# Routed expert tiles: the w_lo quarters 2 and 3 made by VectorE instead of GpSimd

### Which function is being tuned?

```python
# x = x + L0_ffn(L0_cond(x)); x = x + L1_ffn(L1_cond(x))
def L1_ffn(x, Wr, W1, b1, W2, b2):            # H=256, M=1024, E=8, K=2
    probs = softmax(einsum('bsh,eh->bse', x, Wr))
    top_v, top_i = top_k(probs, 2); top_v /= sum(top_v)
    for e in range(8):
        w_e = sum(where(top_i == e, top_v, 0), -1)
        h = gelu(x @ W1[e].T + b1[e], exact)
        out += (h @ W2[e].T + b2[e]) * w_e[..., None]
```

### What does the change do?

In the routed stage VectorE makes all four `w_lo` quarters of the next tile, one behind each unit, and GpSimd makes none. The first routed tile's quarters (before the loop) are made as before. Other stages are untouched.

```diff
@@ VectorE, routed_step(t)
                     dve.tensor_tensor(h_lo[:, u, :], bank[u][:, :], h_hi[:, u, :].bitcast(F32), ALU.subtract).then_inc(moe_lo, 1)
                     if u == 1 and t < TILES - 1:
                         tokens_lo(t + 1, 1 - slot)
-                    if u < 2 and t < TILES - 1:
+                    if t < TILES - 1:
                         split_lo(W_MO + t + 1, 1 - slot, u)
                     if u == 1 and t:
                         results(t - 1)
@@ GpSimd
-            split_set(W_MO + 1, 1)
             pool.wait_ge(x1_out, 32)
             for t in range(TILES):
                 add_results(t)
-                if t + 2 < TILES:
-                    split_set(W_MO + t + 2, t % 2)
```

### Where does the old version spend its time?

How to read it: one execution, slowest core, us unless ns; L and a number is a source line. 1 busy time by engine, 2 the same in 40 slices (tenths; PEclk the granted TensorE clock), 3 DMA queues, 4 the chain that set the end, 5 groups by cost and what they waited for, 6 DMA issues and landing times.

```text
span 1047.4 us, 15923 instructions
## 1 busy us (share of the span) xinstructions
PE 919.9 (88%) x5950; PEld 831.2 (79%) x5950; DVE 602.8 (58%) x933; ACT 501.4 (48%) x879; POOL 360.5 (34%) x196
## 2 busy tenths in 40 slices
PE   0478999999999999999999999935988989888895
PEld 0466777788888888889999999925988888888884
DVE  2586533332223232234698898853788777777872
ACT  2362422232242233234555555316877777777772
POOL 1463020010010001003345555342455666555555
PEclk9986999999999999999999999966999999999998
DMA  7124986030013002005545555126777777776662
GB/s 222 49 81 113 254 214 157 2 100 0 0 58 134 0 12 69 0 6 175 163 142 179 172 171 172 49 66 236 207 193 191 193 195 196 205 208 202 181 197 31
DMA packets 56045, 135.95 MB, mean 130 GB/s; under 512 B 9492, under 2 KB 26516, under 8 KB 55989
## 3 DMA queue, kind: packets, MB, share of 16 engines
q1 hardware_dynamic: 42242, 105.69, 32.4%
q0 software_dynamic: 12800, 28.50, 12.6%
q10 hardware_dynamic: 946, 1.03, 0.3%
HBM read 105.40 MB, written 29.79 MB: 129 GB/s over the span
## 4 chain that ended last, share of the span: by engine, by line
PE 50%; DVE 19%; POOL 9%; DMA 8%; issue 5%; ACT 5%; SPq 3%; POOLq 0%; ACTq 0%; DVEq 0%
PE bank L1010 15%; PE bank L1012 15%; PE bank L1011 15%; DVE w_lo L544 5%; POOL w_lo L936 5%; POOL out L993 3%; DMA big<-in_moe_b 3%; DVE big L735 2%; DMA raw<-in_w_moe 2%; DVE h_lo L550 2%; ACT w_hi L345 2%; DVE mix L735 2%; DMA cvec<-in_cond_v 2%; PE bank L1075 1%; DVE big L888 1%
## 5 line engine op out<-in xcount | busy, mean ns | idle before, releaser
L936 POOL TENSOR_TENSOR w_lo<-raw,w_hi 128x1024 fp32r<-128x1024 f32 x86 | 221.8, 2739 | 412.1 <-ACT w_hi L345 412.0
L550 DVE SCALAR_TENSOR_TENSOR h_lo<-bank,h_hi 128x512 fp32r<-128x512 f32 x192 | 132.0, 690 | 253.8 <-ACT h_hi L350 253.6
L350 ACT ACTIVATE h_hi<-bank 128x512 fp32r<-128x512 f32 x192 | 114.3, 597 | 328.0 <-PE bank L1012 266.8
L1010 PE MATMUL bank<-act_hi,w_hi 128*128 (+2 forms) x528 | 181.2, 343 | 37.8 <-DVE w_lo L561 37.5
L544 DVE TENSOR_TENSOR w_lo<-raw,w_hi 128x1024 fp32r<-128x1024 f32 x86 | 183.8, 2139 | 38.4 <-ACT w_hi L345 38.4
L345 ACT ACTIVATE w_hi<-raw 128x1024 fp32r<-128x1024 f32 x172 | 182.3, 1063 | 46.4 <-DMA raw<-in_w_moe 45.8
L1010 PE MATMUL bank<-h_hi,w_hi 128*128 128x256 f32 (+1 forms) x528 | 184.8, 350 | 6.2 <-DVE h_lo L566 3.7
L1011 PE MATMUL bank<-act_lo,w_hi 128*128 (+2 forms) x528 | 178.5, 338 | 0.0
L1012 PE MATMUL bank<-act_hi,w_lo 128*128 (+2 forms) x528 | 178.4, 338 | 0.0
L1011 PE MATMUL bank<-h_lo,w_hi 128*128 128x256 f32 (+1 forms) x528 | 177.6, 336 | 0.0
L1012 PE MATMUL bank<-h_hi,w_lo 128*128 128x256 f32 (+1 forms) x528 | 177.5, 336 | 0.0
(11 more groups left out here) (175 smaller groups left out, 1476.5 us busy)
## 6 DMA issues: line engine op xcount, KB each, us to landing
raw<-in_w_moe SPq DMA_DIRECT2D x92, 512.0 KB, 4.8
raw<-in_w_ex SPq DMA_DIRECT2D x64, 512.0 KB, 4.0
routed_x<-pad_rows POOLq DMA_DIRECT2D x2, 8385.0 KB, 43.4
raw<-in_w_sh SPq DMA_DIRECT2D x12, 512.0 KB, 4.4
big<-routed_x SPq DMA_DIRECT2D x22, 258.0 KB, 4.3
big<-in_moe_b SPq DMA_DIRECT2D x23, 128.0 KB, 4.4
big<-in_xT SPq DMA_DIRECT2D x4, 512.0 KB, 14.7
raw<-in_w_l SPq DMA_DIRECT2D x4, 512.0 KB, 14.9
```

The source lines that it names most:

```text
L350: act.activation(h_hi[:, u % RING, :], bank[u % RING][:, :], ACT.Relu).then_inc(hi, 1)
L550: dve.scalar_tensor_tensor(h_lo[:, u % RING, :], bank[u % RING][:, :], 0.0, h_hi[:, u % RING, :].bitcast(F32), ALU.max, ALU.subtract).then ...
L936: pool.tensor_tensor(w_lo[:, slot, c], raw[:, q, :], w_hi[:, slot, c].bitcast(F32), ALU.subtract)\
L1010: pe.matmul(out, a_hi, b_hi, start=start, stop=False, skip_group_check=True)
```

### How fast was the old version?

| | |
|---|---|
| median of 3 | 1047.69 us (1046.64 to 1048.77) |
| profiled execution: its own time, its span | 1049.12 us, 1047.4 us |
| busy, share of the span | PE 88%, PEld 79%, DVE 58%, ACT 48%, POOL 34% |
| mean granted TensorE clock | 0.963 |
| DVE `w_lo`, L544, 128x1024, 86 instructions | 183.8 us, mean 2139 ns |
| POOL `w_lo`, L936, 128x1024, 86 instructions | 221.8 us, mean 2739 ns |
| DVE `h_lo`, L897, in the window 660 to 1040 us | 61.3 us, mean 684 ns |
| POOL indexed additions, L993, 46 instructions | 71.7 us, mean 1559 ns |
| PE waits for DVE `h_lo` L897, 660 us to the end | 29.7 us in 38 waits, longest 0.8 us |
| window 720 to 1040 us: PE busy, clock, DMA share | 286.00 of 320 us, 0.99, 0.68 |
| window 200 to 500 us: PE busy, clock | 299.73 of 300 us, 0.99 |
| landing of a load or an addition (median) | raw quarter 4.8 us, bias 4.4 us, indexed addition 4.6 us |

### What happened to the run time?

New time over old: 0.9915, so faster.

| | before | after |
|---|---|---|
| median of the runs | 1048.2 us (5 runs, 1046.64 to 1048.77) | 1039.52 us (5 runs, 1035.18 to 1041.77) |
| profiled execution: its own time, its span | 1049.12, 1047.4 us | 1035.18, 1033.5 us |
| tile 1 to tile 22, `h_lo` of unit 0 | 289.61 us, 21 x 13.79 | 281.96 us, 21 x 13.43 |
| indexed addition, issue to landing, median in 800 to 900 us | 4.6 us | 9.3 us |
| raw quarter, same window | 4.7 us | 7.1 us |

The ratio is 0.9915, with a 95% interval of 0.9898 to 0.9932: 8.7 us less, where 34 were forecast. The profiled execution after is the fastest of the five; its gain (13.9 us) is larger than the median's, and the spread of the runs has grown from 2 to 7 us.

What follows compares the result with a forecast made beforehand. The prediction took a GpSimd and VectorE loop to bound the routed stage, with TensorE's 12.04 us a tile below it. 21 x (13.79 - 12.15) = 34 us gave 1013.5 us, between 1008 and 1023; chance of faster 0.94.

Steps and rivals of the forecast that it cites:

- GpSimd's two quarters set the period before, through VectorE's long quarter: Routed stage before the change: a GpSimd and VectorE loop, with a 4.42 us VectorE quarter, sets 13.79 us a tile.
- VectorE has room for all four quarters: Routed stage after the change: VectorE's tile comes to about 9.8 us, under TensorE's 12.04.
- TensorE alone needs 12.04 us a tile: Routed stage: a tile's 96 matmuls and one set of transposes make 12.04 us on TensorE.
- SyncE's order leaves 1 to 2 us of slack: Routed-stage loads: biases stand behind an addition's landing, 4.6 us, and take 4.4 more; estimated slack 1 to 2 us.
- crowded DMA: Routed-stage loads: named as what can eat the 1 to 2 us of slack in SyncE's order.
- its longest period was 12.6 us: Routed stage after the change: the case of 12.6 us periods, gaining 25 us.
- the 37 that 21 x 1.75 had promised: Routed stage, 21 periods: the gain of 37 us with nothing between TensorE's matmuls.
- The rival that total DMA traffic sets the period of 13.43 us: Routed stage, rival set for the experiments: with a fifth token buffer the time stays at 1034 to 1040 us; no chance given.

### Why was the prediction wrong?

The change took 8.7 us off the kernel (1048.2 to 1039.52 us) where 34 were forecast. The main cause: with GpSimd's quarters gone, SyncE, which issues its loads in program order, stands before each tile's tokens in a wait for the indexed additions of three tiles earlier, and these now land 9.3 us after their issue instead of 4.6. The next biases and raw quarters stand behind it. With a fifth buffer for the tokens, which moves that wait one tile on, where it no longer stops SyncE, the changed kernel took 1009.07 us against 1039.52; the same buffer in the kernel before changed nothing (ratio 0.9997). That the kernel became faster at all is in part luck: a loop of 13.79 us a tile was exchanged for another, which the prediction had taken to be off the path, and it happened to be a little shorter (13.43).

- **That GpSimd's two quarters set the period before, through VectorE's long quarter: right.** A VectorE `w_lo` beside GpSimd's took 4.42 us and one alone 1.21; after the change none is long. The Trainium skill says in "SBUF — State Buffer", section "Who interferes with whom", that a VectorE instruction with two SBUF inputs contends with a GpSimd instruction that reads SBUF, since its second input comes through the read interface that the two share. `raw - w_hi` has two such inputs, and the trace agrees (4.42 against 1.21 us).
- **That VectorE has room for all four quarters: right.** With the fifth token buffer it did them inside a period of 12.04 us, and TensorE was busy 255.43 of 260 us.
- **That TensorE alone needs 12.04 us a tile: right.** In the changed kernel with the fifth buffer tile 1 to tile 22 took 252.93 us, 21 periods of 12.04. The granted clock stayed at 1.00 in that stretch.
- **That SyncE's order leaves 1 to 2 us of slack: this step failed.** It took 4.6 us for the landing of an addition and 4.4 for a bias from the kernel before, and carried them into a kernel that issues its raw loads at other times. In one lap of the chain of waits after the change they took 8.67 and 5.31. That lap goes from the results of a tile through their addition, SyncE's wait, the tokens and the biases to the results two tiles later, and is 27.54 us long; with the old landings it would be 27.54 - 4.07 - 0.91 = 22.56, under two TensorE periods (24.08), 1.5 us of slack, inside the 1 to 2 that the prediction estimated. With the new ones it is 3.5 us too long. A smaller term went the same way: the issue of the first addition, 1.56 us before, is 2.37 in this lap. And the prediction named only the biases, while the next raw quarters stand behind the same wait: with the bias loads moved ahead of it the kernel still took 1021.03 us.
- **Why the landing doubled.** In the kernel before, GpSimd's pace spread a tile's four raw quarters over 11 us. After the change VectorE has made the `w_lo` early, so that the quarters of `raw` are free, but SyncE is blocked, and when it comes free it issues all four within 2.5 us, while the additions are being issued (raw from 887.34, additions at 886.65 and 889.33). These two megabytes are what delays them: with only half the bytes of each quarter loaded, the additions landed in 5.0 us and the kernel took 1005.92 (one run). With all the bytes, but issued over 8.9 us, as the fifth buffer had it, they landed in 6.7. The late addition then blocks SyncE again, so the burst can renew itself each tile (this last is read from the order of the events, not tested alone). The Trainium skill says, in "DMA: Bandwidth & Descriptors", section "Queues, rings and completion order", that each DMA engine takes turns between its queues packet by packet; that a burst on SyncE's queue stretches a transfer on GpSimd's, without shutting it out, agrees with this.
- **The range.** The prediction named crowded DMA as what could eat the slack, but its longest period was 12.6 us, so 1023 at the most, and it gives no source for that figure. The period was 13.43. The 1.39 us above TensorE's 12.04 make 29 us in 21 tiles, most of the 37 that 21 x 1.75 had promised. A term that is multiplied by 21 needs its own worst case.

The rival that total DMA traffic sets the period of 13.43 us is refuted: with the fifth buffer the same bytes went through in a kernel of 1009 us. Moving only the two bias loads ahead of the wait gave 1021.03 us, so the late biases are worth about 18 of the 30 us lost; the rest is left with the loads still behind the wait, and there ScalarE waited 43.6 us for raw quarters. Open is why the runs of the changed kernel spread by 7 us, where those with the fifth buffer spread by 1. A period made of two DMA landings may be the reason; no run tests it.

### What carries over to other kernels?

When a change frees an engine that paced a queue, list every wait in that queue's program order and follow each over as many tiles as its ring is deep: here a lap of two tiles through results, addition, tokens and biases. Do not carry a landing time over from a kernel whose loads were spread out; loads released by one wait go out in a burst and slow whatever lands beside them. A ring one buffer deeper, or loads that need no wait put ahead of the one that does, is worth trying together with such a change: here the deeper ring did nothing alone, the change alone gave 9 us, and both together 39.

### What did the runs show of the hardware?

- The issue of an indexed addition on GpSimd took 1.56 us before the change. After it the first of a pair took 2.37 us where VectorE ran `w_lo` at the same time. The first two fences show the two engines after the change; the second addition, issued as VectorE ends its last quarter at 889.33, takes 1.56 again. The third has a first addition near the end, where no `w_lo` is left to make: 1.55 us.

```profile
886.38 1.22 DVE L544 TENSOR_TENSOR w_lo<-raw,w_hi 128x1024 fp32r<-128x1024 f32 x1
887.51 0.68 DVE L897 TENSOR_TENSOR h_lo<-bank,h_hi 128x512 fp32r<-128x512 f32 x1
888.11 1.22 DVE L544 TENSOR_TENSOR w_lo<-raw,w_hi 128x1024 fp32r<-128x1024 f32 x1
```

```profile
886.65 2.37 POOL L993 DMA_INDIRECT out<-big  x1 [9.38 <-DVE big L888]
889.33 1.56 POOL L993 DMA_INDIRECT out<-big  x1 [0.31 <-issue]
```

```profile
1024.45 1.55 POOL L993 DMA_INDIRECT out<-big  x1 [4.16 <-DVE big L888]
```

- What VectorE's quarter pays depends on what GpSimd does beside it: beside GpSimd's 128x1024 subtractions it grew from 1.21 to 4.42 us, beside an addition's issue it stayed at 1.22.
- The landing of an indexed addition followed the loads beside it: 9.3 us median with four 512 KB quarters issued within some 2.5 us, 6.7 with them spread over 8.9 us (fifth buffer), 4.6 with them spread over 11 us (kernel before), and 5.0 with quarters of half the bytes, issued over 4.7 us.
